# The hidden layer of a per-pixel perceptron, computed with its weights standing still and 512 pixels moving

### What is the reference?

```python
# layer 0, x: (8, 64, 256, 256), K = 9, HIDDEN = 32
h = relu(einsum('bchw,co->bohw', x, w1) + b1[None, :, None, None])
ks = relu(einsum('bohw,o->bhw', h, w2[:, 0]) + b2[0]) * 20.0 + 1.0
sigma = ks / 3.0
wgt = exp(-gauss_kernel / (2.0 * sigma[..., None, None] ** 2))
wgt = wgt / sum(wgt, axis=(-2, -1), keepdims=True)
low_freq = sum over the 81 taps of (shifted x) * (the pixel's weight of the tap)
enhanced = x + low_freq
x1 = (enhanced - mean) / sqrt(var + 1e-05)       # per image and channel
# layer 1
sf, cf = normalised filters per pixel and per channel
out = sum over 9 taps of (shifted x1) * cf * sf
result = x1 + conv3x3(leaky(out), Wc) + bc
```

### What was edited?

The hidden matmul is turned round. The first layer's weights (128x64) are the stationary operand and 512 pixels move; two such matmuls, for two column groups q, write the two halves of the 128 partitions of one bank, so one bank holds a pair of pieces, and a band has two pairs (e). ScalarE adds the first bias and thresholds the bank (128x512) into SBUF. TensorE then sums: 128 pixels of that tile are stationary and a 128x4 matrix of output weights moves, 8 matmuls a band, all into 32 columns of one PSUM bank, which also holds the turned parts. VectorE's first width step reads that bank and adds the second bias. VectorE's threshold and sum, GpSimd's product, and the constants prepared for them at the start are gone.

```diff
-MLP_COLS, MLP_N = _columns(("w1", 2 * HID), ("w2", 2 * HID), ("b1", 2 * HID), ("b2", 1))
+MLP_COLS, MLP_N = _columns(("w1", 2 * HID), ("w2", 4), ("b1", 1), ("b2", 1))
...
-        hm = carve(2 * 256).rearrange("p (n f) -> p n f", n=2)
+        hidden_sb = carve(512)
...
+        first_hidden_sb = [hidden_sb, blurred[:, 0], blurred[:, 1], r_sb[:, 0]]
+        k_ps = banks[1][:, 128:128 + NV]
...
-        def hidden_bank(n, q):
-
-            return h_ps if n > 1 else first_h_ps[q] if n == 0 else first_h_ps[q % 2]
+        def hidden_bank(n, e):
+
+            return first_h_ps[2 * n + e] if n < 2 else h_ps
+
+        def hidden_kept(n, e):
+
+            return first_hidden_sb[2 * n + e] if n < 2 else hidden_sb
...
-            def hidden(n, q):
-
-                m = NQ * n + q
-                if n == 0:
-                    pe.wait_ge(x0_in[q], 16)
-                elif q == 0:
-                    pe.wait_ge(x_in[n], 16)
-                if n:
-                    pe.wait_ge(hmax_done, m if n > 1 else m - 1)
-                for t in range(NT):
-                    c0 = 512 * q + 128 * t
-                    mm = pe.matmul(hidden_bank(n, q)[:, 64 * t:64 * t + 64], band_input(n)[:, c0:c0 + 128], w1_sb,
+            def hidden(n, e):
+
+                p = 2 * n + e
+                if p >= 4:
+                    pe.wait_ge(h_kept, p if p > 4 else 1)
+                for j in range(2):
+                    q = 2 * e + j
+                    if n == 0:
+                        pe.wait_ge(x0_in[q], 16)
+                    elif q == 0:
+                        pe.wait_ge(x_in[n], 16)
+                    mm = pe.matmul(hidden_bank(n, e)[64 * j:64 * j + 64, :], w1_sb, band_input(n)[:, 512 * q:512 * q + 512],
                                    start=True, stop=True)
                 mm.then_inc(h_ready, 1)
+
+            def hidden_sum(n, e):
+
+                pe.wait_ge(h_kept, 2 * n + e + 1)
+                if n:
+                    pe.wait_ge(k1_done, n)
+                    pe.wait_ge(stack_done[0], 1 if n == 1 else n if e or n == 2 else n - 1)
+                if n > 1:
+                    pe.wait_ge(stack_done[1], n - 1)
+                sums = k_ps.rearrange("p (e j t s) -> p e t j s", e=2, j=2, t=NT)
+                for t in range(NT):
+                    mm = pe.matmul(sums[:, e, t], hidden_kept(n, e)[:, 128 * t:128 * t + 128],
+                                   w2_sb.rearrange("p (j s) -> p j s", j=2), start=True, stop=True)
+                mm.then_inc(k_ready, 1)
 
             def turn_parts(n, k):
 
                 pe.wait_ge(parts_done[k], n + 1)
                 if n + k:
                     pe.wait_ge(stack_done[1 - k], n + k)
+                if k and n + 2 <= NBAND:
+                    pe.wait_ge(k1_done, n + 2)
                 pe.transpose(turned_a[k], a_parts[:, k].rearrange("p g v -> p (g v)"), ident16_sb)\
...
-                    for g in (2 * m, 2 * m + 1):
-                        if hidden_at(g):
-                            hidden(*hidden_at(g))
+                    if q == 0 and n == 0:
+                        hidden(2, 0)
+                    if q == (n == 0) and n + 2 < NBAND:
+                        hidden_sum(n + 2, 0)
+                    if q == 1 and n + 2 < NBAND:
+                        hidden(n + 2, 1)
+                    if q == 2 and n + 2 < NBAND:
+                        hidden_sum(n + 2, 1)
+                    if q == 3 and n + 3 < NBAND:
+                        hidden(n + 3, 0)
...
             pe.wait_ge(mlp_in, 16)
-            for q in range(NQ):
-                hidden(0, q)
-            for q in range(2):
-                hidden(1, q)
+            for e in range(2):
+                hidden(0, e)
+            for e in range(2):
+                hidden_sum(0, e)
+            for e in range(2):
+                hidden(1, e)
             pe.wait_ge(bits_in, 16)
             turn_parts(0, 0)
             for u in range(3):
                 spread_a(0, u)
-            for q in range(2, NQ):
-                hidden(1, q)
+            for e in range(2):
+                hidden_sum(1, e)
             spread_a(0, 3)
             for n in range(NBAND):
                 band_steps(n)
 
             pe.wait_ge(l1c_in, 48)
...
+            def keep_hidden(n, e):
+
+                act.wait_ge(h_ready, 2 * n + e + 1)
+                act.activation(hidden_kept(n, e), hidden_bank(n, e), ACT.Relu, bias=b1_c).then_inc(h_kept, 1)
...
+                    if u == 2 and n == 0:
+                        keep_hidden(2, 0)
+                    if u == 4 and n + 2 < NBAND:
+                        keep_hidden(n + 2, 1)
+                    if u == 0 and n and n + 2 < NBAND:
+                        keep_hidden(n + 2, 0)
...
+            act.wait_ge(mlp_in, 16)
+            for e in range(2):
+                keep_hidden(0, e)
+            square(0)
+            for e in range(2):
+                keep_hidden(1, e)
             act.wait_ge(g_done, 2)
-            square(0)
...
-            def hidden_max(n, q):
-
-                m = NQ * n + q
-                dve.wait_ge(h_ready, m + 1)
-                if m >= 2:
-                    dve.wait_ge(ksum_done, m - 1)
-                dve.tensor_tensor(hm[:, m % 2].rearrange("p (t o) -> p t o", t=NT),
-                                  hidden_bank(n, q)[:, 0:256].rearrange("p (t o) -> p t o", t=NT),
-                                  nb1_sb.unsqueeze(1).to_broadcast([128, NT, 2 * HID]), ALU.max).then_inc(hmax_done, 1)
-
-            def hidden_sum(n, q):
-
-                m = NQ * n + q
-                dve.wait_ge(hw_done, m + 1)
-                dve.tensor_reduce(ksum[:, 2 * NT * q:2 * NT * q + 2 * NT],
-                                  hm[:, m % 2].rearrange("p (v o) -> p v o", o=HID), AX_X, ALU.add)\
-                   .then_inc(ksum_done, 1)
-
             def width(n):
 
-                dve.wait_ge(ksum_done, NQ * n + NQ)
-                dve.tensor_scalar(kb, ksum, b2k_c, 0.0, ALU.add, ALU.max).then_inc(k1_done, 1)
+                dve.wait_ge(k_ready, 2 * n + 2)
+                dve.tensor_scalar(kb, k_ps, b2_c, 0.0, ALU.add, ALU.max).then_inc(k1_done, 1)
...
-                    if g < UB and hidden_at(g - 3):
-                        hidden_sum(*hidden_at(g - 3))
...
-                    if hidden_at(g - 1):
-                        hidden_max(*hidden_at(g - 1))
-                    if g >= UB and hidden_at(g - 3):
-                        hidden_sum(*hidden_at(g - 3))
...
-            def hidden_weigh(n, q):
-
-                m = NQ * n + q
-                pool.wait_ge(hmax_done, m + 1)
-                h = hm[:, m % 2].rearrange("p (t o) -> p t o", t=NT)
-                pool.tensor_tensor(h, h, w2_sb.unsqueeze(1).to_broadcast([128, NT, 2 * HID]), ALU.mult)\
-                    .then_inc(hw_done, 1)
...
-    mlp[:, MLP_COLS["w2"]] = np.tile(np.asarray(i["L0_conv_w2"])[:, 0], 2)
-    mlp[:, MLP_COLS["b1"]] = np.tile(np.asarray(i["L0_conv_b1"]), 2)
+    w2 = mlp[:, MLP_COLS["w2"]]
+    for k in range(4):
+        w2[HID * k:HID * k + HID, k] = np.asarray(i["L0_conv_w2"])[:, 0]
+    mlp[:, MLP_COLS["b1"]] = np.tile(np.asarray(i["L0_conv_b1"]), 4).reshape(128, 1)
```

More of the change, by code:

```diff
@@ L49 @@
 NP = (NV - VA) // VP
-FIRST_HIDDEN = {0: 8, 1: 9, 2: 10, 3: 11, 4: 12, 6: 13}
 SUM_SLOTS = 6
@@ L126, in build @@
         cols = sb("cols", [128, 96])
-        w1_sb, w2_sb, nb1_sb, b2_c = (mlpc[:, MLP_COLS[n]] for n in ("w1", "w2", "b1", "b2"))
+        w1_sb, w2_sb, b1_c, b2_c = (mlpc[:, MLP_COLS[n]] for n in ("w1", "w2", "b1", "b2"))
         g81_neg = l0c[:, L0_COLS["g81"]]
@@ L147, in build @@
         cf, cc = columns(16, TAPS), columns(25, TAPS)
-        wmean, bmean, b2k_c = columns(34, 2), cols[0:1, 36:44], columns(44, 1)
-        w2b1, h12 = columns(45, HID), columns(77, MID)
+        wmean, bmean = columns(34, 2), cols[0:1, 36:44]
+        h12 = columns(77, MID)
         eps_c, scratch_c, bs_c = columns(89, 1), columns(90, 1), columns(91, 1)
@@ L173, in build @@
         a_parts = carve(96).bitcast(BF16).rearrange("p (k g v) -> p k g v", k=2, g=GROUPS)
-        ksum, ka, kb, a_pix, s_pix, r_pix = (carve(NV) for _ in range(6))
+        ka, kb, a_pix, s_pix, r_pix = (carve(NV) for _ in range(5))
         res_pix = [carve(NV) for _ in range(2)]
@@ L209, in build @@
             sem(n) for n in ("mlp_in", "l0c_in", "bits_in", "l1c_in", "halo_in"))
-        nb1_done, g_done, setup_l1, borders, ones_done = (
-            sem(n) for n in ("nb1_done", "g_done", "setup_l1", "borders", "ones_done"))
+        g_done, setup_l1, borders, ones_done = (sem(n) for n in ("g_done", "setup_l1", "borders", "ones_done"))
         a_kept, arg_pool = sem("a_kept"), sem("arg_pool")
-        h_ready, hmax_done, hw_done, ksum_done = (sem(n) for n in ("h_ready", "hmax_done", "hw_done", "ksum_done"))
+        h_ready, h_kept, k_ready = (sem(n) for n in ("h_ready", "h_kept", "k_ready"))
```

(37 more changed lines are left out.)

### What did one profiled run look like?

How to read it: one execution, slowest core, us unless ns; L and a number is a source line. 1 busy time by engine, 2 the same in 40 slices (tenths; PEclk the granted TensorE clock), 3 DMA queues, 4 the chain that set the end, 5 groups by cost and what they waited for, 6 DMA issues and landing times.

```text
span 995.7 us, 18474 instructions; the slowest of 8 cores (989.1 to 995.7 us)
## 1 busy us (share of the span) xinstructions
PE 828.8 (83%) x7234; PEld 397.6 (40%) x7234; DVE 836.6 (84%) x1115; ACT 433.1 (43%) x873; POOL 744.7 (75%) x416
## 2 busy tenths in 40 slices
PE   4787888888778876467989898989898989989896
PEld 4676777777667765121222222222222222222222
DVE  3699888988988887598889989888988898889971
ACT  0667777877777786233232222323232223121210
POOL 2357877877877786298888788878888797888770
PEclk9788888988988899557999999999999999999999
DMA  8423333333331120400122222223231313222212
GB/s 202 154 87 88 96 89 88 97 91 107 118 98 45 45 56 24 95 0 1 43 70 59 64 64 64 65 50 78 46 82 43 83 45 75 53 69 59 64 43 64
DMA packets 36896, 71.31 MB, mean 72 GB/s; under 512 B 4701, under 2 KB 21598, under 8 KB 34890
## 3 DMA queue, kind: packets, MB, share of 16 engines
q1 hardware_dynamic: 36522, 69.87, 26.9%
q10 hardware_dynamic: 288, 0.27, 0.1%
HBM read 36.31 MB, written 16.78 MB: 53 GB/s over the span
## 4 chain that ended last, share of the span: by engine, by line
PE 53%; DVE 34%; issue 8%; ACT 2%; DMA 1%; POOL 1%; SPq 0%; DVEq 0%; POOLq 0%; ACTq 0%
PE bank L531 25%; PE bank L515 13%; DVE bank L1011 6%; PE bank L448 5%; PE bank L392 4%; DVE work L1027 4%; DVE work L1020 4%; DVE work L859 3%; DVE work L837 2%; PE bank L479 2%; DVE work L822 2%; DVE work L868 2%; DMA image<-in_x 1%; DVE work L796 1%; DVE work L1011 1%
## 5 line engine op out<-in xcount | busy, mean ns | idle before, releaser
L1011 DVE TENSOR_TENSOR work<-bank,image 128x1024 f32<-128x1024 f32 (+1 forms) x231 | 276.4, 1205 | 56.0 <-PE bank L515 55.9
L531 PE MATMUL bank<-image,l1c 64*64 64x512 f32 x2304 | 313.0, 618 | 12.5 <-DVE work L1027 12.5
L515 PE MATMUL bank<-work,sel_sf 108*128 108x512 bf16 x585 | 186.4, 401 | 47.4 <-ACT work L694 32.5
L448 PE MATMUL bank<-work 128*64 128x128 f32 (+1 forms) x2304 | 163.5, 295 | 24.5 <-ACT work L629 23.5
L629 ACT ACTIVATE work<-work 128x1024 f32<-128x1024 f32 x128 | 134.5, 1051 | 70.4 <-DVE work L859 68.7
L448 PEld LDWEIGHTS bank<-work 128*64 128x64 f32 x2304 | 136.9, 155 | 39.0 <-ACT work L629 28.9
L515 PEld LDWEIGHTS bank<-work,sel_sf 108*128 108x128 bf16 x585 | 35.5, 98 | 257.3 <-issue 165.1
L694 ACT ACTIVATE work<-bank 108x1024 bf16<-108x1024 bf16 (+1 forms) x33 | 33.4, 1012 | 208.9 <-PE bank L498 208.9
L1264 POOL TENSOR_TENSOR work<-work 128x1024 f32<-128x1024 f32 (+1 forms) x33 | 77.0, 2332 | 56.6 <-DVE work L1020 56.1
L859 DVE TENSOR_TENSOR work<-l0c,bank 128x1024 f32<-128x1024 f32 x83 | 99.3, 1201 | 22.4 <-PE bank L448 21.7
L531 PEld LDWEIGHTS bank<-image,l1c 64*64 64x64 f32 x2304 | 61.8, 132 | 139.2 <-issue 110.8
(11 more groups left out here) (121 smaller groups left out, 1071.0 us busy)
## 6 DMA issues: line engine op xcount, KB each, us to landing
work<-image SPq DMA_DIRECT2D x128, 128.0 KB, 2.4
out<-work SPq DMA_DIRECT2D x64, 256.0 KB, 3.3
image<-in_x SPq DMA_DIRECT2D x14, 1024.0 KB, 5.8
work<-in_xt SPq DMA_DIRECT2D x51, 256.0 KB, 3.5
work<-in_xt SPq DMA_DIRECT2D x17, 288.0 KB, 3.8
image<-in_x SPq DMA_DIRECT2D x4, 256.0 KB, 6.7
work<-in_x SPq DMA_DIRECT2D x1, 1024.0 KB, 7.4
l1c<-in_l_const SPq DMA_DIRECT2D x1, 571.5 KB
```

What stands on the lines that cost most here:

```text
L448: mm = pe.matmul(low_ps[m % 2][C * s:C * s + C, out_lo:out_hi], xt_sb[:, NG * q + j, s, :], moving[s][:, lo:hi], start=(j == 0), stop=(j = ...
L515: mm = pe.matmul(spread_ps[u % 2][:, 512 * k:512 * k + 512], sel_sf_sb[:, t, :], sf_st[:, i % 2, 512 * k:512 * k + 512], start=True, stop= ...
L531: mm = pe.matmul(conv_ps[C * h:C * h + C, s, :], wconv_sb[C * s:C * s + C, t, :], E[C * s:C * s + C, r0:r0 + 2, dx:dx + W], start=(t == 0) ...
L1011: dve.tensor_tensor(dst.rearrange("p (r w) -> p r w", w=W), spread.rearrange("p (r w) -> p r w", w=W), E[:, r0:r0 + rows_of(i), dx:dx + W] ...
```

### What were the times without the change?

| stage of the span, us | PE busy | DVE busy | ACT busy | POOL busy | granted PE clock |
|---|---|---|---|---|---|
| 0 to 20, loads and first perceptron | 8.60 | 4.47 | 1.49 | 4.26 | 1.00 |
| 20 to 40, first widths and weights | 12.60 | 16.39 | 10.34 | 5.91 | 0.99 |
| 40 to 75, first bands | 30.11 | 27.09 | 22.21 | 20.54 | 0.76 |
| 75 to 373, the other bands | shown below | | | | |
| 373 to 400, end of layer 0, statistics | 15.89 | 20.80 | 17.69 | 17.19 | 0.90 |
| 400 to 996, layer 1 | 518.31 | 502.38 | 153.25 | 462.85 | 0.95 |

### What happened to the run time?

Faster: a run takes 2.9% less time than it did.

The kernel takes 970.42 us (median of 4 runs, 965.89 to 971.8) against 998.46 us before. The ratio is 0.9713, with a 95% interval of 0.9681 to 0.9746, so about 28 us are gone. The profiled execution took 971.8 us, and the span of its slowest core is 970.0 us.

The account below looks back on a forecast made before the run. It took layer 0's bands to be set by the fullest engine, then ScalarE at 17.3 us, times waiting of 1.12: 1.6 us less a band, 25 us, cut by a third to about 17, so 981 us, between 969 and 994.

Parts of the forecast that it names:

- The removed work, 3.3 us a band on VectorE and 2.9 on GpSimd: Layer 0's bands: VectorE loses four thresholds and four sums, 3.3 us a band; GpSimd loses four products, 2.9 us.
- never ahead of anyone for long: Layer 0's bands: GpSimd's removed product, 4 x 0.728 = 2.9 us a band, was said to hold up no engine for long.
- The fullest engine times the share of waiting: Layer 0's bands: fullest engine, ScalarE at 17.3 us, times 1.12 gives a 19.4 us band, 1.6 less, 25 us over 15.5 bands.
- A third taken off for hand-overs: Layer 0's bands: new waits between TensorE, ScalarE and VectorE, and lumped hidden matmuls delaying the blur, cut 25 us to about 17.
- TensorE level: Layer 0's bands: TensorE's hidden and summing matmuls take 4.7 us a band against 5.0 before, so it stays about level.
- the feared 2.2 us a band: TensorE in layer 0: a pair's matmuls don't overlap; with hand-over stops of ScalarE and TensorE, about 1006 us; slower had 0.09.
- make ScalarE the fullest engine: Layer 0's bands: two added 128x512 copies, 0.58 us each, 1.2 us a band, bring ScalarE from 16.1 to 17.3 us.
- a microsecond at most: Kernel start, where the first perceptron stands ahead of everything: the change alters it by a microsecond at most.

### Why the direction and the range were right, and several of the steps were not

**The outcome.** 981 us were forecast, between 969 and 994. The change takes 28 us off 998, to 970.4, so the gain was forecast at 17 and the time lies near the range's lower end. Most of the gain is this: per band, two kinds of work left one short run of dependent VectorE steps, the run from the reciprocal of the weight sums to the copy of the turned parts that TensorE waits for. VectorE's own threshold and sum stood in it with 0.66 us. GpSimd's product stood beside the subtraction that splits a number into bf16 parts, which took 0.53 us of the chain before and 0.19 after. The run fell from 9.0 to 7.8 us (mean of all cores), and the bands as a whole from 361.6 to 336.5. With constant work of VectorE put back at that one place of the new kernel (0.8 us a band) it took 979.4 us; with one 0.7 us multiplication of GpSimd put back, a step ahead of where the old product fell, it took 980.9 us; with the full loads of both engines put back it took 993.9 us and the stage of the bands 361.4 us, which is the old kernel's length. The two single places were not run together.

**The removed work, 3.3 us a band on VectorE and 2.9 on GpSimd.** The amounts were right: in bands of core 0 VectorE's busy time fell from 20.3 to 17.1 us and GpSimd's from 17.9 to 15.2. What the prediction made of them was not. It called GpSimd's product something that was never ahead of anyone for long. That step failed. Four multiplications of that size a band, put back with no reader, cost 11.7 us, and one of them, beside a short VectorE step of the run, costs 11.8. The old product's own share is smaller than that: it lengthened the run by 0.34 us a band and the single multiplication by 0.55. It was judged by what waits on its result, and what counted was a VectorE step beside it that doesn't use its result. By the Trainium skill, "SBUF — State Buffer", section "Who interferes with whom", the pair of ports that VectorE shares with GpSimd is the only contention between engines in that memory, and it is an exclusive lock; the traces agree with the lock, since a VectorE cast of 32 columns took 0.72 us when it began 0.01 us behind a GpSimd multiplication of 0.69 us, and 0.17 us with none beside it.

**"The fullest engine times the share of waiting."** The prediction took the band to be 1.12 times the fullest engine, ScalarE at an expected 17.3 us, and so 1.6 us shorter. It also took the old band for 21 us, as if 16 bands filled 340 us. They fill 361.6, a band is 22.9, and each engine's busy time in it was put about 8% too low (VectorE 18.7 for 20.3). A band became 22.94 - 21.30 = 1.64 us shorter (mean of twelve, core 0), which looks like a hit and isn't one. ScalarE came out at 18.3 us, and by the same rule the band would be 20.5 us. Time of VectorE at three of its four places in a band costs nothing that the runs show: 3.3 us a band of extra reductions cost 12.2 us, and the one quarter of them in the run cost 12.3. A rule of shares can't see that.

**A third taken off for hand-overs.** The prediction cut 25 us to 17, as TensorE's sum waits for ScalarE's threshold, VectorE's step for that sum, and lumps of hidden matmuls delay the blur. This is the term that was mis-sized: the bands gave 25.1 us. That this is the prediction's own number before it took the third off is luck, as the rule behind that number failed. In the stretch from 75 to 373 us TensorE's sum waited 0.2 us in all for the threshold, and VectorE's first width step waited for nothing (slowest core). In program order the hidden matmuls of a pair stand a column group ahead of their sum.

**TensorE level.** Right: 4.7 us of perceptron matmuls a band were expected where 5.0 were. A pair of hidden matmuls, priced at 1.1 us, took 1.16, and a summing matmul, priced at 0.31, took 0.30, so 4.7 us. The halves of a pair do overlap, and the feared 2.2 us a band did not come.

**ScalarE.** Two thresholds of 0.68 us, not 0.58, a band. They were expected to make ScalarE the fullest engine. It is level with TensorE (18.2 and 18.4 of 20.74 us in the short band). One threshold does stand on the chain now, but no run isolates what it costs.

**The start, "a microsecond at most".** Wrong. The first blur comes 5.4 us sooner. Before, VectorE had to do a threshold of band 1, and so to wait for band 1's load, between the width steps of band 0. With that wait alone put back into the new kernel, the first exponents start 3.6 us later and it takes 972.8 us. The prediction looked at the amount of work ahead of the first band, not at the order of VectorE's queue.

**What stays open.** Either single place put back lengthens the run by 0.52 to 0.55 us a band, which is 7 to 8 us over 14 bands, and the kernel by 12. In the same way the change shortened the run by 1.2 us and the band by 1.8. The bands come in short and long ones, and the remainder goes with their mix: of twelve bands of core 0 six were long (21.8 to 22.1 us; granted clock 0.77 in some and 0.84 in others) and six short (20.3 to 20.7 us, 0.84 to 1.00) in the new kernel, and eight were long with GpSimd's single multiplication. TensorE's granted clock goes along with it. Over the same twelve bands of all cores it averages 0.87 in the old kernel, 0.84 in the new one, 0.81 with GpSimd's single multiplication, 0.82 with VectorE's single place and 0.80 with both full loads, and within each kernel the longer bands tend to have the lower clock. Whether the lower clock makes the bands longer or only comes with them wasn't tried. Open too is what the rest of the change (the hidden matmuls and the threshold on the chain, the shorter first piece of the run) gives or costs by itself.

### What carries over to other kernels?

Where no engine is full, look for the run of small dependent steps on the chain that another engine waits for, and price a change by what it takes out of that run; 0.8 us a band there cost as much here as 3.3 us spread over the band, those 0.8 among them. Look at what another engine does beside each short VectorE step: one that takes three or four times its usual length and ends together with a GpSimd instruction (here 0.72 us for 0.17) is the sign of it, even if no wait is recorded. An instruction of a later stage in an engine's queue carries its wait into the earlier stage, so an early stage should not stand behind a later stage's load.

### What did the runs show of the hardware?

- VectorE's 128x32 casts and subtractions on SBUF end with a GpSimd multiplication or addition that was running when they began. The cast took 0.17 us alone and 0.72 us beside a GpSimd multiplication of 0.69 us; the subtraction 0.19 us alone and 0.60 beside the product of 0.72 us. In the old kernel, on all cores between 75 and 330 us, each of the 256 that began with over 0.25 us of a GpSimd instruction ahead ended 0.03 to 0.06 us behind it, and the 104 with none beside them took 0.15 to 0.17 us. The trace shows this as busy time of VectorE, not as a wait. VectorE's reciprocal of the same size isn't held so: it took 0.33 to 0.36 us with a GpSimd instruction running past its start by over 0.25 us (112 times).
- The width step with the same two operations took 0.98 us on average when it read SBUF and 0.15 us reading a PSUM bank (12 of each, core 0, stretch 75 to 340 us). Most of that came back at once in the cast behind it, whose piece of the chain grew from 0.17 to 0.74 us.
- Two fp32 matmuls of 128x64 weights and 512 columns, written to the two halves of a bank's partitions, took 1.16 us together, four records of 0.66 us.
- ScalarE's threshold with a bias column took 0.68 us on a 128x512 bank, where the plain copy of the same shape took 0.58 us.
